# Keeping the gated input instead of its two products: Bm's product and the mix move into the recurrence of a decoder layer

### What is the reference?

```python
x = x + attention(layernorm(x))                 # 16 heads, one shared k and v
# second block: q = layernorm(x), k = v = ctx
def step(carry, xs):
    r, state = carry
    qt, kt, vt = xs
    r = decay * r + kt * vt
    retained = (qt * r).reshape(B, D)
    inp = retained @ Wi.T + bi
    gate = jax.nn.sigmoid(inp @ Wg.T + bg)
    blended = gate * state + (1.0 - gate) * inp
    state = jnp.tanh(blended @ A.T + inp @ Bm.T)
    out = state @ Wo.T + bo
    return ((r, state), out)
x = x + out                                     # of all 256 steps
x = x + int8_feed_forward(layernorm(x))         # one scale for the whole tensor
```

### What does the change do?

`inp` goes to HBM in the mix's place, and the drive is neither computed in the slot nor stored. In the recurrence Bm's product of `inp` and A's product of the mix fill a chunk; the mix is made by Pool from the scaled gate and `inp`, two chunks ahead. A is turned with the factor -1/GATE_SCALE instead of -0.5. In the slot, Wo's product of the attention goes from step 7 to 8, the gate's from 12 to 13, tanh from 13 to 15. Pool also scales and writes the gates of all batches but the last two. SBUF tiles `mix`, `drive` and the blocks of drive rows go; two chunks of mix (`mix4`) come.

```diff
 # Pool, in the slot
+                if s.active(GATE) and s.batch(GATE) < B - 2:
+                    pl.wait_ge(V("th_ready"), s.count(GATE, 2, 2))
+                    pl.tensor_scalar(gate[:, :, :, bass.ds(s.batch(GATE), 1)].rearrange("p k q a -> p k (q a)"),
+                                     th[:, :, :], 0.5 * GATE_SCALE, 0.5 * GATE_SCALE, ALU.mult, ALU.add)\
+                      .then_inc(V("gate_ready"), 1)
 # Pool, in the recurrence
+            def mix_block(c):
+                if c == 1:
+                    pl.wait_ge(V("gate_ready"), B)
+                    pl.wait_ge(V("early_inp"), 16 * 3)
+                    pl.wait_ge(V("kept_inp"), 2)
+                if c == HALF:
+                    pl.wait_ge(V("late_inp"), 16 * (B // 2))
+                wait(pl, V("step_summed"), 4 * (c - 2) + 1)
+                t = 4 * (c % HALF)
+                pl.tensor_scalar(mix4[:, c % 2], gate[:, :, 4 * c:4 * c + 4, :], -GATE_SCALE, None, ALU.add)                  .then_inc(V("mix_begun"), 1)
+                pl.wait_ge(V("mix_begun"), c)
+                pl.tensor_tensor(mix4[:, c % 2], mix4[:, c % 2],
+                                 inp_half[c // HALF][:, :, :, t:t + 4].rearrange("p k b t -> p k t b"), ALU.mult)                  .then_inc(V("mix_made"), 1)
+            mix_block(1)
             for n in range(S // 16):
                 for c in range(4):
+                    if 4 * n + c + 2 < 2 * HALF:
+                        mix_block(4 * n + c + 2)
                     if 4 * n + c >= 3:
                         rstd3(n, c - 3)
 # TensorE, in the slot
-            def drive_rows(s, dst):
...
-                for m in range(KD):
-                    for k in range(KD):
-                        ins = pe.matmul(dst[:, m * D:(m + 1) * D], inp[:, k, m * P:(m + 1) * P], BmT[:, k, :],
-                                        start=(k == 0), stop=(k == KD - 1))
-                ins.then_inc(V("d_drive"), 1)
...
+                    if step == 8 and s.active(TAIL):
                         pe.wait_ge(V("attnT_ready"), s.count(TAIL, 1, 1))
...
-                    if step == 12 and s.active(GATE):
+                    if step == 13 and s.active(GATE):
                         pe.wait_ge(V("inp_ready"), s.count(GATE, 2, 2))
...
-                    if step == 14 and s.active(GATE) and not last and not nearly:
-                        drive_rows(s, dbank[1])
 # TensorE, in the recurrence
-            def turn_drive(c, m):
...
-                ins = pe.matmul(cbank[c % 3][:, m * P:(m + 1) * P], dblk[:, c % 2, m * P:(m + 1) * P], ident[:, :],
-                                start=(m == 0), stop=False, is_transpose=True, skip_group_check=True)
+            def inp_product(c, m, k):
...
+                t = 4 * (c % HALF)
+                pe.matmul(cbank[c % 3][:, m * P:(m + 1) * P].rearrange("p (t b) -> p b t", b=B),
+                          BmT[:, k, m * P:(m + 1) * P], inp_half[c // HALF][:, k, :, t:t + 4],
+                          start=(m == 0 and k == 0), stop=False, skip_group_check=True)
             def mix_product(c, m, k):
...
                 ins = pe.matmul(cbank[c % 3][:, m * P:(m + 1) * P].rearrange("p (t b) -> p t b", b=B),
-                                AT[:, k, m * P:(m + 1) * P],
-                                mix_half[c // HALF][:, k, :, t:t + 4].rearrange("p b t -> p t b"),
+                                AT[:, k, m * P:(m + 1) * P], mix4[:, c % 2, k],
                                 start=False, stop=False, skip_group_check=True)
             def fill_chunk(c, piece):
-                if piece < KD:
-                    turn_drive(c, piece)
+                if c > 1:
+                    inp_product(c, piece // KD, piece % KD)
                 mix_product(c, piece // KD, piece % KD)
 # ScalarE, in the slot
-                    if step == 13 and s.active(GATE):
+                    if step == 15 and s.active(GATE):
...
-                    if step == 15 and s.active(GATE) and not last and not nearly:
-                        copy_drive(s, dbank[1])
 # VectorE, in the slot
-                    if step == 14 and s.active(GATE) and s.batch(GATE) != B - 2:
-                        blend(s)
...
-                    if step == 15 and s.active(GATE) and s.batch(GATE) != B - 2:
+                    if step == 14 and s.active(GATE) and s.batch(GATE) >= B - 2:
+                        keep_inp(s)
+                    if step == 15 and s.batch(GATE) == B - 1:
                         scale_gate(s)
```

More of the change, by code:

```diff
@@ L44 @@
 D0_ORDER = [("q", QKV, 1, 0), ("wo", TAIL, 1, 0), ("gate", GATE, 1, 0)]
-D1_ORDER = [("kv", QKV, 1, 0), ("inp", GATE, 1, 0), ("drive", GATE, 1, 0)]
+D1_ORDER = [("kv", QKV, 1, 0), ("inp", GATE, 1, 0)]
 class Slot:
@@ L139, in bass_decoder_layer @@
         x2_dram = nc.dram_tensor("x2_rows", (S, B, D), F32).ap()
-        drive_dram = nc.dram_tensor("drive_rows", (S, B, D), F32).ap()
-        mix_dram = nc.dram_tensor("mix_parts", (B, D, S), F32).ap()
+        inp_dram = nc.dram_tensor("inp_parts", (B, D, S), F32).ap()
         ident = sb("ident", [P, P])
@@ L191, in bass_decoder_layer @@
         x3 = pool[:, :].rearrange("p (n d) -> p n d", d=D)
-        mix_half = [t.rearrange("p (k b t) -> p k b t", k=KD, b=B) for t in (pool[:, 0:8192], late[:, :])]
+        inp_half = [t.rearrange("p (k b t) -> p k b t", k=KD, b=B) for t in (pool[:, 0:8192], late[:, :])]
         xin = sb("xin", [P, 2, KD, D])
@@ L217, in bass_decoder_layer @@
         th = sb("th", [P, KD, S])
-        mix = sb("mix", [P, KD, S])
-        drive = early("drive", [KD, D])
         w8_raw = sb("w8_raw", [P, KD, D // 4], mybir.dt.int32)
@@ L229, in bass_decoder_layer @@
         scol = sb("scol", [P, KD])
-        dblk, xblk = cin[:, :, 0, :], xin[:, :, :, :].rearrange("p i k d -> p (i k) d")
+        xblk = xin[:, :, :, :].rearrange("p i k d -> p (i k) d")
+        mix4 = cin[:, :, 0, :].rearrange("p i (k t b) -> p i k t b", k=KD, b=B)
         state = xres
@@ L250, in bass_decoder_layer @@
             attnT_ready bias_added x2_ready x2_biased x2_stored ln2_stats ln2_moments ln2_eps ln2_rstd xn2_ready
-            csq_ready r_ready gated inp_ready th_ready gate_ready mixed mix_stored early_mix last_mixed late_mix drive_ready drive_kept drive_stored kv_copied w8_cast
-            a_scaled a_parts gates_ready drive_turned u_high u_full u_low step_summed state_ready state_sorted rows_ready
+            csq_ready r_ready gated inp_ready th_ready first_gates gate_ready inp_stored early_inp kept_inp late_inp mix_begun mix_made kv_copied w8_cast
+            a_scaled a_parts gates_ready u_high u_full u_low step_summed state_ready state_sorted rows_ready
             x3_ready ln3_stats ln3_moments ln3_eps ln3_rstd xn3_ready amax_ready
@@ L256, in bass_decoder_layer @@
             bg_halved
-            t_xhat t_heads t_ctx t_attn t_v t_xn2 t_max d_q d_wo d_gate d_kv d_inp d_drive""".split()
+            t_xhat t_heads t_ctx t_attn t_v t_xn2 t_max d_q d_wo d_gate d_kv d_inp""".split()
         sems = {n: sem(n) for n in names}
@@ L262, in bass_decoder_layer @@
         q_loaded = [sem(f"q_loaded{i}") for i in range(RING)]
-        dblk_loaded = [sem(f"dblk_loaded{i}") for i in range(2)]
         xblk_loaded = [sem(f"xblk_loaded{i}") for i in range(4)]
@@ L271, in bass_decoder_layer @@
                    "q": "q_biased", "wo": "x2_ready", "gate": "th_ready",
-                   "kv": "kv_copied", "inp": "inp_ready", "drive": "drive_ready"}
+                   "kv": "kv_copied", "inp": "inp_ready"}
         EMPTIED_PER = {"q": 2, "gate": 2, "inp": 2}
@@ L294, in bass_decoder_layer @@
         turned = [(parked[:, n], dst, scale) for n, (dst, scale) in enumerate(
-            ((WiT, 1.0), (WgT, 1.0), (AT, -0.5), (BmT, 1.0), (WoT, 1.0), (W8T, 1.0)))]
+            ((WiT, 1.0), (WgT, 1.0), (AT, -1.0 / GATE_SCALE), (BmT, 1.0), (WoT, 1.0), (W8T, 1.0)))]
         HALF = S // 8
@@ L371, in body @@
                     ins.then_inc(V("x2_biased"), 1)
+                if s.active(GATE) and s.batch(GATE) < B - 2:
[3 more added lines that the diff above has]
+                      .then_inc(V("gate_ready"), 1)
             slots(pl, body)
             pl.wait_ge(V("setup_e"), 3)
-            pl.tensor_scalar(qf[:, :, :], AT[:, :, :], -2.0 / GATE_SCALE, None, ALU.mult).then_inc(V("a_scaled"), 1)
+            pl.tensor_scalar(qf[:, :, :], AT[:, :, :], -1.0, None, ALU.mult).then_inc(V("a_scaled"), 1)
             pl.wait_ge(V("a_scaled"), 1)
@@ L442, in time_rows, with load_inp, store_inp @@
                 return t[:, bass.ds(s.batch(stage), 1), :].rearrange("(k p) a d -> p (k a) d", p=P)
-            def load_mix(half, k, b0, b1, signal):
-                sp.dma_start(mix_half[half][:, k, b0:b1, :],
-                             mix_dram[b0:b1, k * P:(k + 1) * P, half * S // 2:(half + 1) * S // 2]
+            def load_inp(half, k, b0, b1, signal):
+                sp.dma_start(inp_half[half][:, k, b0:b1, :],
```

(112 more changed lines are left out.)

### What does the profiler show before the change?

The page is one execution under the profiler, slowest core; times in us unless marked ns, Lnnn a source line. Parts: engine busy times, 40 slices in busy tenths (PEclk is TensorE's granted clock), DMA queues, the critical chain, the costliest instruction groups (busy, mean ns, idle before and its releaser), DMA issues.

```text
span 1218.3 us, 33143 instructions
## 1 busy us (share of the span) xinstructions
PE 1166.4 (96%) x12517; PEld 925.5 (76%) x12517; DVE 946.3 (78%) x3137; ACT 644.5 (53%) x1481; POOL 310.1 (25%) x497
## 2 busy tenths in 40 slices
PE   4789999999999999999999999889999999999978
PEld 3456777777777777777777776568999999999978
DVE  4778888888888888888888887444777787777867
ACT  2255666666666666666666665643333333333356
POOL 2122333223232322323232231231111111111170
PEclk8689999999999999999999999999999999999989
DMA  7434444553544454354445433444331111111115
GB/s 159 85 76 109 119 121 110 122 126 105 122 118 123 110 121 132 100 123 115 125 110 122 126 97 79 148 112 119 106 107 55 54 55 54 51 58 49 43 75 203
DMA packets 131835, 126.20 MB, mean 104 GB/s; under 512 B 16222, under 2 KB 124510, under 8 KB 128606
## 3 DMA queue, kind: packets, MB, share of 16 engines
q1 hardware_dynamic: 129688, 123.98, 38.3%
q10 hardware_dynamic: 1990, 0.12, 0.1%
HBM read 77.64 MB, written 46.14 MB: 102 GB/s over the span
## 4 chain that ended last, share of the span: by engine, by line
PE 90%; DVE 3%; DMA 3%; issue 2%; ACT 1%; SPq 1%; ACTq 0%; POOL 0%; DVEq 0%; POOLq 0%
PE bank L637 14%; PE bank L866 11%; PE bank L830 10%; PE bank L651 9%; PE bank L696 9%; PE bank L708 9%; PE bank L764 5%; PE bank L629 5%; PE bank L806 4%; PE bank L669 4%; PE bank L677 2%; PE bank L744 2%; PE bank L817 2%; DMA q_parts<-late 1%; PE bank L892 1%
## 5 line engine op out<-in xcount | busy, mean ns | idle before, releaser
L1205 DVE TENSOR_REDUCE late<-bank 128x2 f32<-128x512 f32 x512 | 343.9, 683 | 128.0 <-PE bank L708 122.8
L923 ACT ACTIVATE pool<-bank 128x512 f32<-128x512 f32 x512 | 299.4, 600 | 210.7 <-PE bank L696 210.5
L708 PE MATMUL bank<-late,pool 96*128 96x256 bf16 x1024 | 201.5, 280 | 14.5 <-DVE late L1205 8.3
L696 PE MATMUL bank<-pool,late 97*128 97x512 bf16 x512 | 194.9, 384 | 1.4 <-ACT pool L923 1.4
L708 PEld LDWEIGHTS bank<-late,pool 96*128 96x128 bf16 x1024 | 99.2, 100 | 105.3 <-DVE late L1205 20.0
L923 ACT ACTIVATE xres<-bank 128x64 f32<-128x64 f32 x256 | 57.4, 224 | 214.3 <-PE bank L866 213.3
L923 ACT ACTIVATE late<-bank 128x512 f32<-128x512 f32 (+1 forms) x192 | 102.7, 535 | 59.9 <-PE bank L651 34.6
L339 POOL TENSOR_SCALAR ln<-ln 128x2 f32<-128x2 f32 x64 | 14.7, 229 | 441.3 <-DVE ln L1128 441.3
L651 PE MATMUL bank<-pool,late 128*32 128x256 f32 x2048 | 126.2, 388 | 0.2 <-ACT pool L923 0.2
L866 PE MATMUL bank<-uh,Apart 128*128 128x32 f16 x3060 | 117.5, 177 | 1.3 <-DVE uh L1295 1.0
L1295 DVE TENSOR_TENSOR uh<-attn,xres 128x64 f16<-128x64 f32 x255 | 57.5, 226 | 64.9 <-ACT xres L923 63.5
(11 more groups left out here) (127 smaller groups left out, 2226.6 us busy)
## 6 DMA issues: line engine op xcount, KB each, us to landing
pool<-q_parts SPq DMA_DIRECT2D x192, 128.0 KB, 4.1
q_parts<-late SPq DMA_DIRECT2D x96, 128.0 KB
xin<-in_x_dram SPq DMA_DIRECT2D x32, 256.0 KB, 3.1
xres<-in_x_dram SPq DMA_DIRECT2D x32, 256.0 KB, 3.1
cin<-in_ctx_dram SPq DMA_DIRECT2D x32, 256.0 KB, 3.4
x_rows<-xres SPq DMA_DIRECT2D x32, 256.0 KB, 2.2
mix_parts<-mix SPq DMA_DIRECT2D x32, 256.0 KB, 2.4
drive_rows<-late SPq DMA_DIRECT2D x32, 256.0 KB, 2.5
```

What stands on the lines that cost most here:

```text
L696: pe.matmul(sbank[step % 2][:, :], kb[0:MROW + 1, r, kt * P:(kt + 1) * P], qx[0:MROW + 1, r, h:h + 2, :], start=True, stop=True).then_inc( ...
L708: ins = pe.matmul(mbank[step % 2][:, e * S:(e + 1) * S], qx[0:MROW, r, h + e, m * P:(m + 1) * P], kb[0:MROW, r, :], start=True, stop=True)
L923: act.activation(dst, src, func, **kw).then_inc(V(signal), 1)
L1205: dve.tensor_reduce(mx[:, s.ring(MAXES, 2), H * m + h:H * m + h + 2], mbank[step % 2][:, :].rearrange("p (e q) -> p e q", e=2), AX_X, ALU. ...
```

### How fast was the old version?

| | us |
|---|---|
| median of 3 executions | 1221.59 |
| the profiled execution | 1220.19 (span 1218.3) |
| TensorE busy, span | 1166.4 (96%) |
| VectorE busy, span | 946.3 (78%) |
| ScalarE, Pool busy | 644.5, 310.1 |
| stretch 200 to 400 (slots): TensorE, VectorE, ScalarE, Pool | 199.59, 167.19, 128.68, 59.57 |
| stretch 860 to 1000 (recurrence): TensorE, VectorE, ScalarE, Pool | 139.95, 112.19, 49.25, 23.33 |
| one slot, one step of the recurrence | 23.7, 1.29 |

### Did it help?

The edit saved 2.9% of the run time.

The changed kernel takes 1184.39 us (median of 4 executions, 1184.09 to 1184.92) against 1220.28 us (median of 4, 1218.26 to 1221.66): the ratio is 0.9708, 95% interval 0.969 to 0.9725. Three stretches are set apart by the starts of the first and the last u_high of the recurrence, taken from the trace.

| | before, us | after, us | difference |
|---|---|---|---|
| start to first u_high (slots, passage) | 830.9 | 787.4 | -43.5 |
| first to last u_high (recurrence) | 328.1 | 336.0 | +7.9 |
| last u_high to the end | 59.3 | 58.9 | -0.4 |
| span | 1218.3 | 1182.3 | -36.0 |

What follows compares the result with a forecast made beforehand. TensorE was taken to bound the slots, with TensorE and the chain nearly level in the recurrence: 1221.6 - 50 (slots) - 5 (passage) - 5 (recurrence step) + 46 (Pool) = 1208 us, range 1165 to 1245.

Steps and rivals of the forecast that it cites:

- the gain of the slots: Batch slots: without Bm's product each slot loses about 1.7 us, some 50 us over 30 slots, nearly all kept.
- the price of Pool's work: Recurrence: Pool's mix product, about 0.75 us in each of 62 blocks, delays VectorE; about 46 us back, an estimate.
- the passage to the recurrence: Ahead of the recurrence: the two last products and the wait for kept rows give about 5 us more.
- The relief of VectorE: Slots: VectorE loses its two 0.7 us operations to other places, so nearly all of the 50 us should be kept.
- TensorE's row of products in a step of the recurrence: Recurrence: filling no longer than before if both products go at Wo's pace; step falls from 1.29 to 1.27 us, 5 less.
- Pool's hold on VectorE: Recurrence: a Pool operation shuts out VectorE's with two operands in SBUF, once in each of 62 blocks; about 46 us.
- The strongest way to the other side: Recurrence: Bm's scattered PSUM write takes 0.43 us, not 0.24; each of 256 steps grows some 0.14 us, about 1245 us.
- its 1165 us: Recurrence: Pool's operations find gaps instead of delaying VectorE; the kernel then takes about 1165 us.

### Why was the prediction right in its direction and wrong in its size?

The forecast was faster, 1208 us, with a chance of 0.60 for faster; the kernel took 1184.39 us, inside the range of 1165 to 1245 us, but with a gain of 36 us where 12 to 14 had been forecast. Two terms were too large, and they pull in opposite directions: the gain of the slots by 11.5 us, and the price of Pool's work by 34 us. Term by term:

- **The main cause: Bm's product out of the slots, and the moves that let TensorE use the room.** From the start to the first u_high (VectorE's first operation of a step of the recurrence) the time fell by 43.5 us (830.9 to 787.4). With the product alone all but taken out of the kernel before, the time was 1198.82 us against 1219.16; with all of the change but the three moves in the slot (Wo's product to step 8, the gate's to 13, tanh to 15), 1204.08 us; the moves took that to 1184.39. A slot went from 23.71 to 23.03 us by the product and to 22.36 us with the moves. The prediction had 50 us from the slots and 5 from the passage to the recurrence, 55 in all, reasoning that TensorE was busy for all but 0.4 of 200 us and that nearly all of 1.7 us a slot would be kept. The block did hold TensorE for 1.73 us; kept were 1.35 us a slot, some 40 us in 30 slots, and some 3 us elsewhere. A busy TensorE had hidden how close ScalarE stood behind it: where the product was taken out without the moves, TensorE sat idle for 0.59 us in each slot, until ScalarE had done a tanh and the first exponential behind it. The moves put the tanh behind the exponentials, but with nothing laid between two score products any more, 0.38 us a slot stay lost: 0.28 until ScalarE's exponential frees the bank, 0.10 behind VectorE's maximum. The prediction looked at VectorE's load for this and not at ScalarE's order.
- **The relief of VectorE** was a reason given for keeping the gain. With the gates scaled on VectorE again the kernel took 1187.23 us (1181.25 to 1188.49), which can't be told from 1184.39. VectorE's mix was not put back by itself; without the moves, all the rest of the change, the mix included, was worth some 2 us up to the first u_high (809.7 against 807.5).
- **TensorE's row of products in a step of the recurrence**: right in the main. The prediction had the step fall to 1.27 us, the length of the chain of tanh, u_high and the products behind it, 5 us less in all. With Pool's mix left out the u_highs stand 1.277 us apart on average and the recurrence is 3.7 us shorter than before (324.4 against 328.1), though TensorE does four products of Bm in a chunk in place of two transposes. The prediction's condition for this, that both products go at the pace of Wo's, held only for the mix product (0.22 us from start to start); Bm's takes 0.30 us, and the row still fits behind the chain.
- **Pool's hold on VectorE**: the mechanism was right and the size wrong, and this is the term that failed the sum. The prediction took 0.75 us in each of 62 blocks, 46 us; measured were 11.6 us (336.0 with Pool's mix, 324.4 without), 0.19 us a block. It took the whole of Pool's second operation as lost to VectorE's chain and left the first out. In fact the first one (a tensor_scalar) holds VectorE's two-operand instructions for about 0.24 of its 0.86 us, the second (a tensor_tensor) for about 0.70 of its 0.86, and the second begins while VectorE does its row work (bn_stats of the layer norm, one operand, 0.42 us, its usual length), so that u_high meets only the last 0.13 us of the hold. Begun about 0.45 us later, the same two operations cost another 31 us of recurrence, 1213.6 us for the kernel: then u_high took 0.72 us in place of 0.23. That Pool's operations fell where they cost little was luck of placement, which the prediction had named (its 1165 us) but not worked out.
- **The strongest way to the other side**, that Bm's product writes PSUM in a scattered order and takes the 0.43 us of the old mix product, did not come: it takes 0.30 us, hidden by the chain. The old mix product had in fact held TensorE for 0.49 us in the kernel before:

```profile
961.22 0.66 PE L830 MATMUL bank<-pool,AT 128*128 128x128 f32 x2
...
961.71 0.40 PE L806 MATMUL bank<-WoT,xhat 128*128 128x128 f32 x2
```

The slow order is that of the old product: with packed writing and a strided read of one word, Bm's product took 0.49 us too (420 ns a pass in place of 316), the step 1.45 us, and the kernel 1216.15 us.

The measured sum: 1220.3 - 43.5 (slots and passage) - 3.7 (TensorE's row in the recurrence) + 11.6 (Pool) - 0.4 (end) = 1184.3 us.

The Trainium skill, page "SBUF — State Buffer", section "Who interferes with whom", says that a VectorE instruction with two operands in SBUF contends with a GpSimd instruction that reads SBUF, and one with at most one, outside the 2-port modes, does not. The traces agree: u_high, 0.23 us alone, took 0.72 us beside Pool's tensor_tensor, and bn_stats beside it kept its 0.42 us. The same page, section "SBUF: two separate sides", has the pair of ports go to whichever instruction starts first, for the whole instruction. The traces differ, with a hold of 0.24 of 0.86 us for the tensor_scalar and 0.70 of 0.86 us for the tensor_tensor, and the measurement decides.

The same page's note on cachelines (section "Door 1") lets four f32 words in a row be read at full pace and has each step to another 16-byte line pay. By the read that is what the trace shows: 404 to 420 ns a pass for single words, 316 or less for runs of four. The note adds that scattered access to PSUM slows products considerably. Here the scattered write, together with the read in runs of four, added 40 ns a pass (316 against 276 packed), or 0.08 us to a product that takes 0.22 us packed; the two were not taken apart.

### What carries over to other kernels?

When an engine is busy all the time, work taken off it uncovers the next one: look in the timeline at which engine's results it would then be waiting for, and in what order that engine gives them, before the whole block is counted as gain; three moves in the slot, a tanh going behind the exponentials that free the banks among them, were worth as much here (20 us) as removing the product without them. When Pool is given work beside a chain on VectorE, its price is not its duration but the overlap of the part of it that holds VectorE with VectorE's two-operand instructions, so place it where VectorE does work with one operand. For a product that must reorder, prefer the order that reads in runs of four f32 words and scatters into PSUM over the one that reads single words.

### What did the runs show of the hardware that was not expected?

- Pool's tensor_scalar on 128x256 f32, read as two runs of 128 words, took 0.86 us, longer than one on 128x512 (0.70 us, the rounding in the feed-forward). It takes as long where VectorE is idle beside it (786.01 to 786.88), so this isn't the hold of VectorE; the cause stays open.
- Of those 0.86 us it kept VectorE's two-operand instructions out for about 0.24 us; the tensor_tensor of the same length for about 0.70 us.
- An f32 pass of 128x128 took 276 to 280 ns packed, 313 to 316 ns reading runs of four and writing scattered, and 404 to 420 ns reading single words and writing packed. As passes overlap, a product of two passes held TensorE for 0.22, 0.30 and 0.49 us.
